# Queries and relative keys of sequence 0 computed one stage earlier and passed on through DRAM

## The diff under test

The transposed x, the queries and the relative keys of sequence 0 are made in slots 6 to 10 of the causal stage, in its own buffers, with three kinds of uses added to its list. They are stored to DRAM. At the head of the relative stage the skewed read and a load of the queries are issued first, and the work for sequence 0 is gone from TensorE, ScalarE and the sync engine's list.

```diff
+        @block.sync
+        def _(sp):
+            wait_taken(sp, ("next q", 1))
+            sp.dma_start(store["first_q"], next_q[:]).then_inc(next_out, 16)
+            for half in range(2):
+                wait_taken(sp, ("next rel", 2 * half + 1))
+                heads = slice(half * PAIRS, half * PAIRS + PAIRS)
+                sp.dma_start(store["rel"][0][:, heads, 0:WIDE], next_rel[:, heads, :]).then_inc(next_out, 16)
+            sp.wait_ge(next_out, 16 * 3)
...
+                if n == NEXT:
+                    next_turn_x()
+                if n in (NEXT + 1, NEXT + 2):
+                    next_project_q(n - NEXT - 1)
+                if n in (NEXT + 3, NEXT + 4):
+                    next_relative_keys(n - NEXT - 3)
...
+            def next_project_q(half):
+                wait_taken(pe, ("next x",))
+                out = begin(("next q", half))
+                for m in range(4):
+                    for c in range(EC):
+                        at = (4 * half + m) * P
+                        last = nc.tensor.matmul(out[:, m * S:(m + 1) * S], relative["w_q"][:, c, at:at + P],
+                                                next_xT[:, c, :], start=(c == 0), stop=(c == EC - 1))
+                last.then_inc(raw, 1)
...
             def fetch_rel(b, half):
                 wide, heads = store["rel"][b % 2], slice(half * NP, half * NP + NP)
-                sp.wait_ge(rel_out[half], 16 * (b + 1))
+                wait(sp, rel_out[half], 16 * b)
...
+            fetch_rel(0, 0)
+            sp.dma_start(q[:, 0], store["first_q"]).then_inc(q_loaded, 16)
+            fetch_rel(0, 1)
             sp.wait_ge(rel_v_ready, 1)
...
-            send_rel(0, 0)
-            send_rel(0, 1)
-            fetch_rel(0, 0)
-            fetch_rel(0, 1)
...
             pe.wait_ge(zeroed, 1)
-            project_x(0)
-            project_q(0, 0)
-            project_q(0, 1)
             pe.wait_ge(rel_k_ready, 1)
-            for half in range(2):
-                relative_keys(0, half)
+            pe.wait_ge(q_loaded, 16)
...
             for quad in range(NQ):
                 load_k(0, quad)
             nc.scalar.activation(gain[:, 1:3], gain[:, 1:3], ACT.Tanh).then_inc(tanh_done, 1)
-            take_x(0)
-            take_q(0, 0)
-            take_q(0, 1)
-            for i in range(4):
-                take_rel(0, i)
             for piece in range(NCH):
                 load_v(0, piece)
```

More of the change, by code:

```diff
@@ L176, in causal_attention_weights, with causal_attention @@
     return w, loads
-def causal_attention(nc, shared, name, weights):
+def causal_attention(nc, shared, name, weights, relative, store):
     NQ, STRIP, STRIPS = 4, 32, 4
@@ L201, in causal_attention @@
         oT = buf.sb("oT", [P, EC, S])
+        NEXT = 6
+        REL, PAIRS = 2 * MAXREL, H // 2
+        WIDE = S - MAXREL + REL - 1
+        next_xT, next_q = buf.sb("next_xT", [P, EC, S]), buf.sb("next_q", [P, PAIRS, S])
+        rel_wide, next_rel = buf.sb("rel_wide", [P, WIDE]), buf.sb("next_rel", [S, H, WIDE])
         norm = Norm(buf, shared)
@@ L212, in causal_attention @@
         av_done, o_taken, rden_ready = buf.sem("av_done"), buf.sem("o_taken"), buf.sem("rden_ready")
+        rel_k_less, rel_k_ready, next_out = buf.sem("rel_k_less"), buf.sem("rel_k_ready"), buf.sem("next_out")
         def is_batch(b):
@@ L238, in causal_attention @@
                 uses += [("v", n + 1)]
+            if n == NEXT:
+                uses += [("next x",)]
+            if n in (NEXT + 1, NEXT + 2):
+                uses += [("next q", n - NEXT - 1)]
+            if n in (NEXT + 3, NEXT + 4):
+                uses += [("next rel", 2 * (n - NEXT - 3) + odd) for odd in range(2)]
         place = {u: i for i, u in enumerate(uses)}
-        by_act = [u[0] in ("x", "oT", "turn", "v") for u in uses]
+        by_act = [u[0] in ("x", "oT", "turn", "v", "next x", "next q", "next rel") for u in uses]
         rank = [sum(by_act[:i + 1]) if by_act[i] else i + 1 - sum(by_act[:i + 1]) for i in range(len(uses))]
@@ L342, in project_out, with next_turn_x, next_relative_keys @@
                 last.then_inc(raw, 1)
+            def next_turn_x():
+                pe.wait_ge(norm.x_ready, 1)
+                out = begin(("next x",))
+                for c in range(EC):
+                    last = nc.tensor.transpose(out[:, c * S:(c + 1) * S], x[:, 0, c * P:(c + 1) * P], ident[:S, :S])
+                last.then_inc(raw, 1)
[3 more added lines that the diff above has]
+                for m in range(4):
+                    for c in range(EC):
+                        at = (4 * half + m) * P
+                        last = nc.tensor.matmul(out[:, m * S:(m + 1) * S], relative["w_q"][:, c, at:at + P],
+                                                next_xT[:, c, :], start=(c == 0), stop=(c == EC - 1))
+                last.then_inc(raw, 1)
+            def next_relative_keys(half):
+                if half == 0:
+                    pe.wait_ge(rel_k_ready, 1)
+                wait_taken(pe, ("next q", 1))
+                outs = [begin(("next rel", 2 * half + odd)) for odd in range(2)]
+                for i in range(4):
+                    for odd in range(2):
+                        rows = slice(odd * DH, odd * DH + DH)
+                        last = nc.tensor.matmul(outs[odd][:S, i * WIDE:(i + 1) * WIDE], next_q[rows, 4 * half + i, :],
+                                                rel_wide[rows, :], start=True, stop=True, tile_position=(odd * DH, 0))
+                        if i == 3:
+                            last.then_inc(raw, 1)
             project_x(0)
@@ L411, in take_oT, with take_next_x, take_next_q, take_next_rel @@
                     taken_act, 1)
+            def take_next_x():
+                wait_raw(act, ("next x",))
+                nc.scalar.copy(next_xT[:], bank(("next x",))[:, 0:EC * S].rearrange("p (c s) -> p c s", c=EC)).then_inc(
+                    taken_act, 1)
+            def take_next_q(half):
+                wait_raw(act, ("next q", half))
+                nc.scalar.mul(next_q[:, 4 * half:4 * half + 4, :],
+                              bank(("next q", half))[:, 0:4 * S].rearrange("p (m s) -> p m s", m=4), DH ** -0.5).then_inc(
+                    taken_act, 1)
+            def take_next_rel(i):
+                wait_raw(act, ("next rel", i))
+                first = i // 2 * PAIRS + i % 2
+                nc.scalar.copy(next_rel[:, first:first + PAIRS - 1:2, :],
+                               bank(("next rel", i))[:S, 0:4 * WIDE].rearrange("p (h n) -> p h n", h=4)).then_inc(
+                    taken_act, 1)
             act.wait_ge(ones_ready, 1)
@@ L437, in _ @@
                     take_v(n + 1)
+                if n == NEXT:
+                    take_next_x()
+                if n in (NEXT + 1, NEXT + 2):
+                    take_next_q(n - NEXT - 1)
+                if n in (NEXT + 3, NEXT + 4):
+                    take_next_rel(2 * (n - NEXT - 3))
+                    take_next_rel(2 * (n - NEXT - 3) + 1)
         @block.vector
@@ L481, in _ @@
             take_by_row(("k", 0), kT)
+            rel_k = relative["rel_k"]
+            nc.vector.tensor_scalar(rel_wide[:, WIDE - REL:WIDE], rel_k[:, 0:REL], rel_k[:, REL:REL + 1], None,
+                                    ALU.subtract).then_inc(rel_k_less, 1)
+            wait_apart(dve, rel_k_less, 1, passed)
+            nc.vector.tensor_copy(rel_wide[:, 0:WIDE - REL], rel_wide[:, WIDE - REL:WIDE - REL + 1].broadcast_to(
+                [P, WIDE - REL])).then_inc(rel_k_ready, 1)
             for n in SLOTS:
@@ L2096, in cross_attention_relative @@
         raw, taken_act, taken_dve = buf.sem("raw"), buf.sem("taken_act"), buf.sem("taken_dve")
+        q_loaded = buf.sem("q_loaded")
         rel_out = [buf.sem(f"rel_out{i}") for i in range(2)]
@@ L2106, in cross_attention_relative @@
             "negative_ready", "signs_ready", "alpha_summed", "alpha_ready"))
-        uses = [("x", 0, 0), ("q", 0, 0), ("q", 0, 1)] + [("rel", 0, i) for i in range(4)]
+        uses = []
         for n in range(QUADS + AV_LAG):
@@ L2353, in take_rel @@
                 wait_raw(act, ("rel", b, i))
-                if b >= 1:
-                    act.wait_ge(rel_out[i // 2], 16 * b)
+                if b >= 2:
+                    act.wait_ge(rel_out[i // 2], 16 * (b - 1))
                 first = i // 2 * NP + i % 2
@@ L2892, in build @@
                  "v_image": scratch("v_image", B * IMG, H * DH), "v_audio": scratch("v_audio", B * AUD, H * DH),
+                 "first_q": scratch("first_q", P, H // 2, S),
                  "rel": scratch("rel", 2, S, H, S - 1 + TEXT),
@@ L2918, in build @@
                 start_anew(nc, semaphores)
-                causal_attention(nc, shared, "l1sa", causal)
+                causal_attention(nc, shared, "l1sa", causal, relative, store)
                 start_anew(nc, semaphores)
```

## The computation

```python
# relative cross-attention: 16 heads of 64; the context has 77 text, 16 image and 282 audio rows
q = _heads(x @ Wq)
k = _heads(ctx_t @ Wk)
sim = jnp.einsum('bihd,bjhd->bhij', q, k) * SCALE
dist = jnp.clip(jnp.arange(TEXT)[None, :] - jnp.arange(nq)[:, None], -MAXREL, MAXREL) + MAXREL
k2 = rel_k[dist]
sim = sim + jnp.einsum('bihd,ijd->bhij', q, k2) * SCALE
attn = jax.nn.softmax(sim, axis=-1)
...
# layer 1
x = _layernorm(x + _L1_attn_ref(x, ...), axis=-1)      # causal self-attention
x = _layernorm(x + _L1_xattn_ref(x, ctx_1024, ...), axis=-1)
x = _layernorm(x + _L1_ffn_ref(x, ...), axis=-1)
```

## The kernel as it stood

| what | value |
|---|---|
| time, median of 3 runs | 1865.39 us |
| profiled execution | 1859.32 us, span 1857.5 us |
| PE / DVE / ACT / POOL busy over the span | 1664.9 / 1368.5 / 1018.3 / 804.7 us |
| read of context keys for the relative stage | 64 issues of 375.0 KB |
| write of relative keys | 32 issues of 444.5 KB, median 6.1 us to landing |
| skewed read | 32 issues of 269.5 KB, median 3.6 us to landing |

### Profiler output for the unedited kernel

The page is one execution under the profiler, slowest core; times in us unless marked ns, Lnnn a source line. Parts: engine busy times, 40 slices in busy tenths (PEclk is TensorE's granted clock), DMA queues, the critical chain, the costliest instruction groups (busy, mean ns, idle before and its releaser), DMA issues. The chain is left out here.

```text
span 1857.5 us, 49645 instructions
## 1 busy us (share of the span) xinstructions
PE 1664.9 (90%) x16932; PEld 1251.6 (67%) x16932; DVE 1368.5 (74%) x4960; ACT 1018.3 (55%) x3387; POOL 804.7 (43%) x1409
## 2 busy tenths in 40 slices
PE   6999999999869999985999799759999999999796
PEld 5666666666536666654998677537777777777696
DVE  5799999999445565554888677447787777778798
ACT  3566666666414444435333455457667776677374
POOL 2344434444321111111111455347777777767376
PEclk9999999999989999997999899879999999999899
DMA  9532434323334332210200000166767677765100
GB/s 278 190 106 89 155 104 135 106 95 129 121 87 117 90 80 70 68 29 22 22 2 1 1 2 2 40 142 161 179 164 182 166 185 185 182 177 149 36 20 23
DMA packets 215935, 190.25 MB, mean 102 GB/s; under 512 B 148500, under 2 KB 190308, under 8 KB 215684
## 3 DMA queue, kind: packets, MB, share of 16 engines
q1 hardware_dynamic: 192964, 136.08, 26.9%
q10 hardware_dynamic: 22720, 51.00, 9.4%
HBM read 94.42 MB, written 76.28 MB: 92 GB/s over the span
## 5 line engine op out<-in xcount | busy, mean ns | idle before, releaser
L2549 POOL TENSOR_SCALAR l1xa_probs<-l1xa_probs,l1xa_inverse,l1xa_gain 112x282 f32<-112x282 f32 (+2 forms) x768 | 349.0, 472 | 163.5 <-DVE l1xa_inverse L2446 163.2
L1601 DVE TENSOR_REDUCE l0xa_less_old<-l0xa_ps_r 112x2 f32<-112x750 f32 x128 | 114.3, 936 | 115.2 <-PE l0xa_ps_r L1418 115.2
L2373 ACT ACTIVATE l1xa_probs<-l1xa_ps_s,l1xa_neg_max 112x282 f32<-112x282 f32 (+1 forms) x512 | 191.9, 386 | 0.0
L1141 POOL TENSOR_TENSOR l0sa_probs<-l0sa_kept,l0sa_exps 128x448 f32<-128x448 f32 x64 | 65.1, 1017 | 261.1 <-issue 189.1
L1085 DVE MATCH_REPLACE8 l0sa_left<-l0sa_top,l0sa_left 128x112 f32<-128x112 f32 x672 | 166.9, 258 | 0.7 <-issue 0.5
L2373 ACT ACTIVATE l1xa_probs<-l1xa_text,l1xa_neg_max 112x77 f32<-112x77 f32 x256 | 93.4, 365 | 122.9 <-DVE l1xa_neg_max L2438 122.9
L2453 DVE COPY l1xa_probsT<-l1xa_ps_r 128x448 f32<-128x448 f32 x256 | 143.6, 617 | 17.2 <-PE l1xa_ps_r L2258 14.8
L2258 PE MATMUL l1xa_ps_r<-all_ident,l1xa_probs 112*96 112x112 f32 (+2 forms) x1024 | 134.9, 277 | 17.3 <-DVE l1xa_probsT L2453 8.3
L895 PE MATMUL l0sa_ps_r<-l0sa_audio,ctxp_w_k_audio 128*128 128x282 f32 x512 | 137.5, 408 | 3.8 <-ACT l0sa_values L1037 3.7
L1083 DVE MAX8 l0sa_top<-l0sa_left 128x8 f32<-128x112 f32 x672 | 136.2, 261 | 0.4
L903 PE MATMUL l0sa_ps_r<-ctxp_w_v_audio,l0sa_audio 128*126 128x512 f32 (+1 forms) x288 | 135.7, 599 | 0.4
(11 more groups left out here) (279 smaller groups left out, 3990.4 us busy)
## 6 DMA issues: line engine op xcount, KB each, us to landing
scratch_k<-l0sa_keys SPq DMA_DIRECT2D x32, 750.0 KB, 4.2
l1xa_kT<-scratch_k ACTq DMA_DIRECT2D x64, 375.0 KB, 4.8
scratch_v_audio<-l0sa_values SPq DMA_DIRECT2D x32, 504.0 KB
scratch_rel<-l1xa_rel SPq DMA_DIRECT2D x32, 444.5 KB, 6.1
l1xa_v<-scratch_v_audio ACTq DMA_DIRECT2D x32, 384.0 KB
l1xa_skew<-scratch_rel SPq DMA_DIRECT2D x32, 269.5 KB, 3.6
scratch_spread<-l1xa_probs SPq DMA_DIRECT2D x64, 134.8 KB, 5.8
l0xa_context<-in_ctxT SPq DMA_DIRECT2D x16, 375.0 KB, 3.8
```

Source lines behind the costliest of these rows:

```text
L1601: nc.vector.tensor_reduce(less_old[:, b % 2, first:first + NQ + 1:NQ], banks(("query", n, half))[:S, :, 0:CTX], AX_X, ALU.max, negate=True ...
L2373: last = nc.scalar.activation(probs[:, n % PROBS, h, to:end], sources[j], ACT.Exp, bias=neg_max[:, n % 2, j, h:h + 1], accum_out=total[:, ...
L2549: last = nc.gpsimd.tensor_scalar(at, at, inverse[:, n % 2, j, h:h + 1], gain[:, j:j + 1], ALU.mult, ALU.mult)
```

## Forecast, written ahead of the run

It took TensorE as close to the bound in the causal stage and a chain, with no engine at a limit, at the relative stage's head. 1865.4 - 11 + 8 = 1862.4 us; predicted 1862, range 1854 to 1870.

## On the chip

New time over old: 0.9922, so faster.

The changed kernel took 1851.38 us (median of four runs, 1849.85 to 1852.27), the kernel before 1866.34 us beside it (four runs, 1860.87 to 1871.53): 0.9922 of the time, with a 95% interval of 0.9901 to 0.9942, so 11 to 18 us less. In a later comparison the same pair gave, on one chip, 1850.60 and 1861.06 us (four and thirteen runs), 0.9942 with 0.9921 to 0.9964, so 7 to 15 us less. The changed kernel repeats within 3 us; the kernel before spreads over 8 to 11 us in each comparison, and its median moved more between the two comparisons than that of the changed one. Both intervals hold 11 to 14 us.

What follows compares the result with a forecast made beforehand.

Steps and rivals of the forecast that it cites:

- the head is a chain and the causal stage close to TensorE's bound: Relative stage's head: dependent steps, no engine at a limit; causal stage: TensorE busy 9.12 of 10 us.
- The gain at the head: Head of the relative stage: first sum near 1211 instead of 1222, about 11 us gained and kept.
- undisturbed loads: Head of the relative stage: if the loads are undisturbed, first sum near 1206, gain 16 us.
- the loads could hold one another up until 1217: Relative stage's head: loads together delay queries and skewed read to 1217; with full price paid, 1870 us; slower 0.18.
- The price in the causal stage: Causal stage: transposes 0.4, projection 6.3, relative keys 2.2 us move in; about 8 of 8.9 us counted as added.
- The discount of 10% for idle time: Causal stage: TensorE idle some 0.9 us in 10, so about 8 of the 8.9 us counted as added.

## Review

### Why the prediction was wrong

The kernel became 10.5 us faster in one comparison and 15.0 in the other, because the head of the relative stage lost a chain: transpose, query projection, relative keys, their store to DRAM and the skewed read back stood between the stage's start and the first softmax, 25.9 us, and now only loads stand there, 8.6 us. That is 17.3 us gained, for 6.2 us that the same work costs in the causal stage. With the added work kept and the head put back the kernel was 6.4 us slower than before (1868.57 us against 1862.15); with the relative keys alone passed on, and the queries made at the head again, it was 12.5 us faster (1849.68 us), which names the way of the relative keys through DRAM, at the head of the stage, as the main cause. 6.4 of the 17.3 us are not the chain's own work but the value loads, which ran beside its store and its read: with these loads held back in the kernel before, the first sum came 19.5 us after the stage's start instead of 25.9.

The prediction forecast 1862 us, 1854 to 1870, and the time was 1851.4, below the range. It had the right mechanism and the sizes of both its terms wrong, the gain too small and the price too large, so that the two errors added up. Point by point:

- That the head is a chain and the causal stage close to TensorE's bound: right. Every added matmul showed in the causal slots.
- The gain at the head, put at 11 us: this step failed. It took for the first skewed read the 9.5 us that it had needed in the kernel before, added 4 us for the queries behind it and 1 for scores, and so expected the first sum 15 us after the start. It came after 8.6, a gain of 17.3 us, more even than the 16 that the prediction named for undisturbed loads. Of the three terms the read was mis-sized most: it landed 5.0 us after its issue, the first scores started 1.9 us later, when the queries were there, and 1.6 us passed from there to the sum. The 9.5 us was not the read's own time: with the value loads held back in the kernel before, the read landed after 3.7 us. The prediction had named that neighbour and then carried the disturbed duration over to a place where the read is issued first and the value loads only 2.6 us later, behind the key loads in their own queue.
- That the loads could hold one another up until 1217, 21 us after the start (the slow case that the prediction named): something near it happened to the second skewed read (16.7 us to landing, 9.0 at most when the value loads came later), for which nothing waited. It happened to the queries as soon as they were put behind that read: the first sum came after 21.0 us and the kernel took 1860.4 us, 0.9992 of before. The size of the gain hangs on the order in which the two reads and the query load are issued.
- The price in the causal stage, put at about 8 us: this step failed too, by 2 us. The prediction summed 8.9 us from durations at the head, where the granted clock was 0.50 in the first half of the projection (6.29 us) and 0.67 on average in the second. In the causal stage it was 1.00, and the five drawn-out slots sum to 5.96 us: 0.30 for the transposes, 3.54 for the projection, 2.12 for the relative keys. Nearly all of the difference is the projection (6.3 us forecast); the relative keys had run at 1.00 at the head already. The discount of 10% for idle time was wrong too: nothing was hidden, as TensorE was idle for 0.88 us of a slot with the new work and without. The Trainium skill, in "TensorE: Matmul & The Clock Gate", section "What's actually happening", has an idle TensorE at half of its full clock until it has been busy; the trace of the kernel before agrees: TensorE had been idle for 5.4 us before the head's transposes, its granted clock was 0.50 in the first 3.1 us of the projection, and 1.00 after it.
- What remains: -17.3 and +6.2 make -11.1 where -3 had been forecast. The later comparison gave -10.5. The first one gave -15.0, and what it has more lies in the kernel before, which took 1866 us in those four runs and 1861 to 1862 in 32 later ones; the changed kernel took 1851.4 and 1850.6 us in the two comparisons. Why those four runs were slower is not known.

### What to carry to other kernels

A chain through DRAM that opens a stage costs more than its busy time (here 25.9 us, in which TensorE was busy for 10.7): count it from the stage's start to the first work that flows. Take each link's time together with what ran beside it, and ask what will run beside it in its new place: the same read took 9.5 us beside the value loads, 5.0 beside the key loads and 3.7 with neither. Work moved from a stage's head, where TensorE had idled, into a full stage is priced at the clock of where it goes. Where several loads open a stage, issue first what the first instruction waits for: here a load behind a read that was held up waited with it, and the kernel lost some 10 us. And pass on only the link that is slow (here the relative keys; the queries hardly mattered).

### What the runs showed of the hardware

- One load of 448 KB took 6.6 us from its issue until the matmuls that waited for it when it stood behind one skewed read (269.5 KB), and 17.5 us behind two, beside the same key and value loads on the other queue. The reads' own time to landing, elsewhere in the trace, has a median of 3.5 us. So the second read ahead of it cost 10.9 us, where 269.5 KB at the 208 GB/s that this stretch moved would be 1.3 us (an estimate from these two numbers).
- The second skewed read, 16.7 and 17.1 us to landing in the two traces of the changed kernel, took 9.0 with the value loads issued later. It shares no queue with them. The first read, issued 1.0 us or 2 us sooner, landed after 5.0 to 5.1 us in all three. Each read fetches rows of 77 elements, 308 bytes. The Trainium skill, in "DMA: Bandwidth & Descriptors", section "Queues, rings and completion order", says that each DMA engine takes turns between the queues that have work for it, a packet at a time; a transfer of many small pieces would then be stretched by every large piece of the other queue. Both measurements agree with that, but no run changed the size of the pieces, so that this is the reason is not shown.
- Eight score matmuls took 2.85 us right after the idle head at a granted clock of 0.50, and 1.46 to 1.52 at 1.00 where the projection had run before them. That is part of why projecting the queries at the head again cost only 1.8 us to the first sum: from the first score matmul to the sum it was 0.93 us there, and 1.63 where TensorE had idled.
